# Attention probabilities transposed in 32x32 blocks on VectorE, and the context product as 32-row tiles

## The diff under test

The exponentials are no longer scaled. VectorE transposes them in 32x32 blocks (`dve.transpose` of 128x512), which leaves, in partitions 32a to 32a+31, the keys of every 32-key block for head a of the quartet. So the product with the context contracts over 32 keys at a time: 64 matmuls of 32 rows, four row groups (`a`), each accumulating in a PSUM bank of its own. Each row group needs the context rows in its own partitions: the normalised context is written to DRAM and read back four times, a copy for each band (`NCB`, double buffered). The reciprocal sums also go through DRAM, to be broadcast over the partitions (`RS`), and VectorE multiplies by them when it copies the product from PSUM to `AC`; the scale of the norm moves into `Bm`, and its offset into a term with the null value. ScalarE no longer copies transposed probabilities or `AC`, and normalises all four tiles of the context. Reciprocal roots on VectorE's small chains move to GpSimd as a power of -1/2. The projection moves to the end of its own group, the order of the local attention in the loop changes, and tiles of spent weights hold the first experts.

```diff
-            def probs_T(b, k, t, first=False):          # TensorE
-                ...
-                for q in range(HG):
-                    ins = pe.transpose(pP[t % 2][:, q * P:(q + 1) * P], SM[:, k, q, t * P:(t + 1) * P], ident)
-            def pv(b, k, t, first=False):
-                ...
-                ins = pe.matmul(pA[:, :], NC[:, k, t, :], PT[:, t, :], start=(t == 0), stop=(t == T - 1))
+            def pv(b, k, it, first=False):
+                if not (first and k == 0):
+                    pe.wait_ge(ac_copied, b)
+                pe.wait_ge(bands_ready[k % 2], it * 128 + 64 * (k // 2 + 1))
+                pe.wait_ge(probsT_ready, b * HG + HG)
+                for pb in range(4):
+                    for t in range(T):
+                        m = t * P + N * pb
+                        for a in range(4):
+                            ins = pe.matmul(pO[:, a, 0:P], NCB[N * a:N * a + N, k % 2, pb, t, :],
+                                            PT[N * a:N * a + N, k % 2, :, m:m + N], start=(pb == 0 and t == 0),
+                                            stop=(pb == 3 and t == T - 1))
+                ins.then_inc(pv_ready, 1)
...
+            def probs_T(b, k):                          # VectorE
+                if not isinstance(b, int) or b >= 2:
+                    dve.wait_ge(pv_ready, b - 1)
+                for q in range(HG):
+                    dve.wait_ge(exp_done, b * (HG + 1) + q + 2)
+                    passed(dve, b)
+                    dve.transpose(PT[:, k % 2, q, :], SM[:, k % 2, q, :]).then_inc(probsT_ready, 1)
             def sums(b, k):
-                dve.wait_ge(exp_done, (b + 1) * (HG + 1))
                 link(dve.tensor_tensor(lsum[:, :], rsum[:, k, :], pn[:, k, :], ALU.add))
-                link(dve.reciprocal(rinv[:, k, :], lsum[:, :]))
-                for q in range(HG):
-                    dve.tensor_scalar(SM[:, k, q, :], SM[:, k, q, :], rinv[:, k, q:q + 1], None,
-                                      ALU.mult).then_inc(probs_normed, 1)
+                link(dve.reciprocal(RV[:, k, 0:HG], lsum[:, :]))
...
+                dve.transpose(RT[:, N * k:N * k + N], RV[:, k, :]).then_inc(rinv_ready, 1)
+            def copy_ac(b, k, it, reads=None):
+                dve.wait_ge(pv_ready, b + 1)
+                dve.wait_ge(rs_landed[k % 2], 16 * (k // 2 + 1) + it * 32)
...
+                dve.tensor_tensor(AC[:, :, N * k:N * k + N].rearrange("p (q a) i -> p a q i", a=4),
+                                  pO[:, :, 0:P].rearrange("p a (q i) -> p a q i", q=HG),
+                                  RS[:, k % 2, :].rearrange("p (a q i) -> p a q i", a=4, q=HG), ALU.mult).then_inc(ac_copied, 1)
...
+            def keep_ctx(b):                            # SyncE's DMA queue
+                sp.wait_ge(ctx_normed, b + 1)
...
+                sp.dma_start(bands_dram[b % 2], NC[:, b % GB, :, :].rearrange("p t c -> p (t c)")).then_inc(ctx_kept, 16)
+            def load_bands(b):
+                sp.wait_ge(ctx_kept, 16 * b + 16)
+                if b >= 2:
+                    sp.wait_ge(pv_ready, b - 1)
+                for a in range(4):
+                    sp.dma_start(NCB[N * a:N * a + N, b % 2, :, :, :].rearrange("j g t c -> j g (t c)"),
+                                 bands_dram[b % 2].rearrange("(g j) x -> j g x", g=4)).then_inc(bands_ready[b % 2], 16)
+            def keep_rinv(b):
...
+            def load_rs(b):
+                sp.wait_ge(rinv_kept, 64 * b + 64)
...
             def body(it, first=False, last=False):      # TensorE
                 for k in range(GB):
...
                         scores(b + 2, (k + 2) % GB, it + (k + 2) // GB, range(0, 2))
...
+                    pv(b, k, it, first)
...
                         scores(b + 2, (k + 2) % GB, it + (k + 2) // GB, range(2, HG))
```

More of the change, by code:

```diff
@@ L158, in perceiver @@
         QK = sb("QK", [P, GB, H, N])
-        SM = sb("SM", [P, GB, HG, M])
-        PT = sb("PT", [P, T, M])
+        SM = sb("SM", [P, 2, HG, M])
+        PT = sb("PT", [P, 2, HG, M])
+        NCB = sb("NCB", [P, 2, 4, T, C])
+        RV = sb("RV", [P, GB, N])
+        RT = sb("RT", [P, P])
         AC = sb("AC", [P, H, P])
@@ L220, in perceiver @@
         gp2 = sb("gp2", [P, G])
-        gwT = sb("gwT", [E, G * P])
+        gwT = xnT[0:E, :]
         b1g = sb("b1g", [P, E, 2])
         b1v = sb("b1v", [P, E, 2])
-        W1s = [sb(f"W1s{i}", [P, 2, 2, P]) for i in range(EB)]
-        W2s = [sb(f"W2s{i}", [P, 2, C]) for i in range(EB)]
+        spent = [WqT, WkT, WvT, Wv]
+        W1s = [w[:, 0:4, :].rearrange("p (v i) m -> p v i m", v=2) for w in spent]
+        W2s = [w[:, 4:6, :] for w in spent]
         for b in range(0, 2 * (E - EB), 2):
@@ L229, in perceiver @@
             W2s.append(CTX[:, b + 1, 0:2, :])
-        hs, hv, hT = ([SM[:, 2 * i + j // 2, j % 2 * 2:j % 2 * 2 + 2, :] for i in range(2)] for j in range(3))
+        hs, hv = ([SM[:, i, 2 * j:2 * j + 2, :] for i in range(2)] for j in range(2))
+        hT = [PT[:, 0, 2 * i:2 * i + 2, :] for i in range(2)]
         pS = [ps("pS0"), ps("pS1")]
-        pP = [ps("pP0"), ps("pP1")]
-        pA, pC = ps("pA"), ps("pC")
+        pO = ps("pO", (P, 4, 512))
+        pP, pA, pC = [pO[:, 0, :], pO[:, 1, :]], pO[:, 2, :], pO[:, 3, :]
         pM = [ps("pM0"), ps("pM1")]
@@ L322, in _ @@
             sp.dma_start(Wo[:, :, :], wo.rearrange("(k p) c -> p k c", p=P)).then_inc(ld_wo, 16)
-            sp.dma_start(Wv[:, :], wv).then_inc(ld_wv, 16)
-            for g in range(1, G):
+            sp.dma_start(Wv[:, :, :], wv.rearrange("c (k p) -> c k p", p=P)).then_inc(ld_wv, 16)
+            load_ctx(GB, 2 * GB, ld_ctx[1])
+            for b in range(2):
+                keep_ctx(b)
+                load_bands(b)
+            load_mask(1)
+            for g in range(2, G):
                 load_ctx(GB * g, GB * (g + 1), ld_ctx[g])
                 load_mask(g)
+            keep_rinv(0)
+            load_rs(0)
+            keep_ctx(2)
+            load_bands(2)
             sp.dma_start(ROWS[:, :, :], rows.broadcast_to([P, 3, C])).then_inc(ld_rows, 16)
@@ L331, in _, with load_expert @@
             sp.dma_start(B2[:, :], b2).then_inc(ld_loc, 16)
[L332 to L335, removed]
+            def load_expert(e):
                 sp.dma_start(W1s[e][:, :, :, :], w1[e]).then_inc(ld_e[e], 16)
                 sp.dma_start(W2s[e][:, :, :], w2[e]).then_inc(ld_e[e], 16)
+            for b in range(B):
+                if b == 1:
+                    sp.wait_ge(vb_copied, 1)
+                    for e in range(EB):
+                        load_expert(e)
+                if b + 1 < B:
+                    keep_rinv(b + 1)
+                if b + 3 < B:
+                    keep_ctx(b + 3)
+                if b + 1 < B:
+                    load_rs(b + 1)
+                if b + 3 < B:
+                    load_bands(b + 3)
+                if b + 3 == 2 * GB - 1:
+                    for e in range(EB, E):
+                        load_expert(e)
             most = G - 1
@@ L381, in out_norm, with x1_norm, ffn_inv @@
                 link(pool.tensor_tensor(y1[:, :], y1[:, :], ROWS[:, 1, :], ALU.add))
-                pool.tensor_tensor(xr, xr, y1[:, :], ALU.add).then_inc(x1_ready, 1)
+                pool.tensor_tensor(x1[:, :], xr, y1[:, :], ALU.add).then_inc(x1_ready, 1)
+            def x1_norm(g):
+                pool.wait_ge(x1_moments, g + 1)
+                passed(pool, g)
+                link(pool_rsqrt(pool, link, cn_v, minus_half, xrs[:, 0:1], xmv[:, 0:1, 1], 1e-5, 1))
+                pool.tensor_scalar(xg[:, :], x1[:, :], xmv[:, 0, 0:1], xrs[:, 0:1], ALU.subtract,
+                                   ALU.mult).then_inc(local_normed, 1)
+            def ffn_inv(p):
+                groups = PASS[p][0]
+                g0, n = groups[0], len(groups)
+                pool.wait_ge(ffn_moments, p + 1)
+                pool_rsqrt(pool, link, cn_v, minus_half, xrs[:, g0:g0 + n], xmv[:, g0:g0 + n, 1], 1e-5,
+                           n).then_inc(ffn_inv_ready, 1)
             pool.wait_ge(ld_mask[0], 16)
@@ L387, in _ @@
             ctx_inv(2, 1)
[L389 to L392, removed]
             def wait_masks():
@@ L396, in wait_masks, with body @@
                     pool.wait_ge(ld_mask[g], 16)
[L398 to L406, removed]
+            def body(it, first=False, last=False):
+                for k in range(GB):
+                    b = it * GB + k
+                    if not (last and k > 0):
+                        if first and k == 1:
+                            wait_masks()
+                        next_mask(b + 3, (k + 1) % 2)
+                    if k == 0 and not first:
+                        out_norm(it - 1)
+                    if k < 2 and not last:
+                        ctx_inv(2 * k, it * 2 + 2 + k)
+                    if k == 0 and not first:
+                        x1_norm(it - 1)
+            next_mask(2, 0)
             body(0, first=True)
@@ L413, in _ @@
```

(139 more changed lines are left out.)

235 lines of the change are left out of this document (101 added, 134 removed).

## What the kernel has to compute

```python
# cross attention: b=16, n=32 queries, m=512 context rows, 128 channels, 16 heads of 64
xn, cn = ln(x), ln(context)
q = heads(xn @ Wq);  k, v = heads(cn @ Wkv)
k, v = with one null key and value ahead
sim  = where(mask, (q * 16 ** -0.5) @ k.T, -max)
attn = softmax(sim)                     # over 513 keys
out  = ln(concat_heads(attn @ v) @ Wo)
x = x + out
x = x + local_attention(ln(x))          # windows, 16 heads of 8
x = x + moe(ln(x))                      # 8 experts, top 2
```

## Where the time went without the edit

| what | value |
|---|---|
| median of 3 runs | 295.69 us (294.9 to 295.86) |
| the profiled execution | 295.1 us, span 293.3 us |
| busy over the span: TensorE, VectorE, ScalarE, GpSimd | 259.1, 206.8, 183.9, 54.1 us |
| busy between 110 and 160 us: TensorE, VectorE, ScalarE | 47.91, 38.12, 36.20 of 50 us |
| busy between 60 and 110 us: TensorE, VectorE, ScalarE | 49.48, 33.65, 35.24 of 50 us |
| DMA share 0 to 20, 20 to 40, 110 to 160 us | 0.97, 0.61, 0.00 |
| chain that ended last | TensorE 68%, VectorE 15%, ScalarE 8% |

### Its profile

The page is one execution under the profiler, slowest core; times in us unless marked ns, Lnnn a source line. Parts: engine busy times, 40 slices in busy tenths (PEclk is TensorE's granted clock), DMA queues, the critical chain, the costliest instruction groups (busy, mean ns, idle before and its releaser), DMA issues.

```text
span 293.3 us, 5462 instructions
## 1 busy us (share of the span) xinstructions
PE 259.1 (88%) x1570; PEld 170.8 (58%) x1570; DVE 206.8 (71%) x810; ACT 183.9 (63%) x421; POOL 54.1 (18%) x167
## 2 busy tenths in 40 slices
PE   0879489999999999989999997999798997999884
PEld 0764246757558576444856644585454746566784
DVE  1958778756668688786868778675844685778855
ACT  0554353867775777886576887657764386575673
POOL 2300702632011623210261321002000020000000
PEclk9999969999999999999999999999999999999998
DMA  7999300000005100000000000000000000000001
GB/s 199 337 385 376 115 0 1 4 0 0 0 2 179 37 3 1 1 2 0 0 0 0 0 0 0 0 2 1 0 3 0 0 2 1 0 2 0 2 1 36
DMA packets 11286, 12.42 MB, mean 42 GB/s; under 512 B 888, under 2 KB 7552, under 8 KB 11264
## 3 DMA queue, kind: packets, MB, share of 16 engines
q1 hardware_dynamic: 9184, 11.11, 11.4%
q10 hardware_dynamic: 2080, 1.05, 1.3%
HBM read 11.90 MB, written 0.26 MB: 41 GB/s over the span
## 4 chain that ended last, share of the span: by engine, by line
PE 68%; DVE 15%; ACT 8%; issue 5%; DMA 2%; POOL 1%; ACTq 0%; SPq 0%; DVEq 0%
PE pS L703 18%; PE pA L719 17%; PE pP L712 8%; PE pM L681 5%; PE pC L760 5%; PE pC L692 2%; DMA VEC<-vec_dram 2%; PE pA L912 1%; PE pC L649 1%; DVE SM L1053 1%; PE pM L789 1%; DVE SM L1254 1%; PE pP L899 1%; PE pS L890 1%; PE pS L899 1%
## 5 line engine op out<-in xcount | busy, mean ns | idle before, releaser
L703 PE MATMUL pS<-cnT,QK 128*128 128x512 f32 x128 | 62.4, 611 | 3.4 <-DVE mrow L1053 1.4
L1053 DVE CUSTOM_DVE_ANT_0 SM<-pS,MB 128x512 f32<-128x512 f32 x64 | 44.0, 691 | 28.1 <-PE pS L703 27.8
L719 PE MATMUL pA<-PT,NC 128*128 128x512 f32 x128 | 62.3, 598 | 0.0
L445 ACT ACTIVATE SM<-SM,negm 128x512 f32<-128x512 f32 x64 | 45.3, 712 | 0.0
L453 ACT COPY PT<-pP 128x512 f32<-128x512 f32 x64 | 36.0, 591 | 11.0 <-PE pP L712 10.8
L712 PEld LDWEIGHTS pP<-CON,SM 128*128 128x128 f32 x256 | 30.6, 141 | 20.3 <-issue 16.8
L712 PE MATMUL pP<-CON,SM 128*128 128x128 f32 x256 | 38.5, 274 | 1.6 <-ACT PT L453 1.6
L703 PEld LDWEIGHTS pS<-cnT,QK 128*128 128x128 f32 x128 | 23.1, 194 | 28.5 <-issue 18.7
L1072 DVE TENSOR_SCALAR SM<-SM,rinv 128x512 f32<-128x512 f32 x64 | 28.1, 502 | 0.6
L470 ACT ACTIVATE AC<-pA,VEC 128x512 f32<-128x512 f32 x16 | 12.4, 773 | 25.7 <-PE pA L719 25.7
L719 PEld LDWEIGHTS pA<-PT,NC 128*128 128x128 f32 x128 | 21.1, 190 | 11.8 <-issue 9.3
(11 more groups left out here) (200 smaller groups left out, 423.3 us busy)
## 6 DMA issues: line engine op xcount, KB each, us to landing
CTX<-ctx_in_dram SPq DMA_DIRECT2D x3, 1024.0 KB, 10.4
CTX<-ctx_in_dram SPq DMA_DIRECT2D x2, 512.0 KB, 7.9
MK<-mask_dram SPq DMA_DIRECT2D x4, 256.0 KB, 9.6
W1s<-w_dram SPq DMA_DIRECT2D x4, 256.0 KB, 7.2
CTX<-w_dram SPq DMA_DIRECT2D x4, 256.0 KB, 3.4
WqT<-wqT_dram ACTq DMA_DIRECT2D x1, 512.0 KB, 5.4
WkT<-wkT_dram ACTq DMA_DIRECT2D x1, 512.0 KB, 8.4
WvT<-wvT_dram SPq DMA_DIRECT2D x1, 512.0 KB, 9.7
```

Source lines behind the costliest of these rows:

```text
L445: act.activation(SM[:, k, q, :], SM[:, k, q, :], ACT.Exp, bias=negm[:, k, q:q + 1], scale=SCALE, accum_out=rsum[:, k, q:q + 1]).then_inc(e ...
L703: pe.matmul(pS[q % 2][:, :], QK[:, k, 4 * q:4 * q + 4, :].rearrange("p h i -> p (h i)"), cnT[:, k % 2, :], start=True, stop=True).then_inc ...
L719: ins = pe.matmul(pA[:, :], NC[:, k, t, :], PT[:, t, :], start=(t == 0), stop=(t == T - 1))
L1053: ins = dve.tensor_tensor_reduce(SM[:, k, q, :], pS[q % 2][:, :], MB[:, k % 2, :], 1.0, -BIG, ALU.add, ALU.max, mrow[:, k, q:q + 1])
```

## On the chip

The changed kernel takes 318.4 us (median of 4, 313.4 to 320.5) against 295.7 us; the forecast was 281 us.

A forecast was written before the change was run, and what follows sets the result against it. TensorE sets the pace at 11.5 us a batch; with TensorE and VectorE near 9.5, 10.5 was expected, 16 us less over 16 batches: 295.7 - 16 + 2 - 1 = 281 us, between 267 and 300; 0.68 faster.

The forecast's parts named there:

- two new trips over DRAM that have a whole batch's time to land: Attention loop: TensorE and VectorE, near 9.5 us each, hand batches over through these trips; 10.5 us a batch expected.
- the moved local attention: Local attention's new order in the loop: the prediction named no cost for it.
- the tail: End of the kernel: a shorter tail gives about 1 us back, against about 2 us of extra DMA at the start.
- TensorE's saving: Attention loop: 2.4 us of transposes and 3.9 of old product go, 4.6 come; TensorE falls from 11.5 to about 9.8.
- the rival: New context product: 128 weight loads in sequence take 6.7 us, 0.4 more than removed; kernel about 303 us; slower 0.27.
- VectorE rise to 9.4 us a batch: Attention loop: from 8.8 us, less scalings and normalisation steps, plus four block transposes and a product copy of about 0.7.

## Looking back

### Why the prediction was wrong

**The main cause.** The change made the kernel slower by three new waits of its program order, and not by the tiles or transposes it brought in. With two of them taken away (the reciprocal sums' trip over DRAM left out, the transpose of the local rows placed behind the context product) the kernel took 302.5 us instead of 318.4; with the third as well (in the loop's last group, the local attention ahead of the last copy of the product) 296.5 us. As ratios to the kernel before, 1.068 became 1.020 and then 1.001 (0.998 to 1.004): the loss is gone. Leaving out the trip also leaves out its traffic and the division by the right sums; the vector multiplication that carries the division stays.

**The step that failed: "two new trips over DRAM that have a whole batch's time to land".** The trip of the context bands had that time: no product in the loop of the changed kernel waited for its bands. The trip of the sums had not. Its DMAs stand in one queue, in program order, behind the 1 MB band loads, which wait for the product of the batch before, and in two batches behind expert weights too. From there it took 1.75 us to issue the bands, 4.5 to 5.1 us to land 2 KB behind them, and 3.0 to 5.5 us for the broadcast. VectorE waited 16.3 us for it in five batches, up to 7.7 us, and TensorE behind VectorE. With the trip alone left out the kernel took 308.6 us. With the sums issued ahead of the bands it took 312.4 us: VectorE no longer waited for sums, but near the end a product waited 3.9 us for its bands. A run with the sums on a queue of their own was not made.

**A term put at nothing: the moved local attention.** The forecast spoke of transposes, products and copies, and gave the new order of the local attention no price. Its row transpose had stood behind the product of its batch; the change put it ahead, where it closes a chain of two norms over VectorE and GpSimd. TensorE waited 13.4 us for it in three groups. With this transpose alone placed behind the product again the kernel took 309.3 us. Likewise the tail was forecast 1 us shorter and came out 8.2 us longer: the softmax of the local attention stood behind the last copy, and the experts' norm behind that. With that softmax alone moved ahead of the copy the kernel took 313.3 us. About half of the tail's excess, 4.3 us, stays even with all three waits taken away; the loop, 2.2 us shorter than before the change, covers part of it.

**What the waits cost beyond themselves.** TensorE's granted clock in the loop fell from 1.00 to 0.93. After a wait of 6.4 us for the local rows it was at the lower of its two levels (1.2 GHz), and the context product that followed took 5.2 us instead of 3.85. With the waits gone the clock was 0.98.

**TensorE's saving: the mechanism held, the size was too large and did not reach the end.** The forecast took 6.3 us a batch off TensorE for the old transposes and product and gave 4.6 back for the new product. The new product takes 3.85 us, better than forecast, and the rival, weight loads one after another at 6.7 us, did not come true: 128 loads took 3.66 us. The Trainium skill's page "TensorEngine Tiling (Array Packing)", section Key Properties, says that different tiles can execute weight loads and matmuls in parallel; the trace agrees, with 29 ns a load in sequence where one record lasts 203 ns. But the removal was over-sized: busy times of groups were added, and these overlap. The chain of waits of the kernel before has them in sequence:

```profile
222.26 0.44 PE pP L712 x4
222.70 0.86 PE pA L719 x2
```

Four transposes take 0.44 us and the two records of one old product 0.86 us, so a batch gave back 4 x 0.44 + 4 x 0.86 = 5.2 us. The saving is 1.4 us by that count, where the forecast had 1.7. With the three waits gone TensorE's busy time fell by less, from 143.6 / 13 = 11.0 to 136.2 / 13 = 10.5 us a batch, and its idle time rose from 6.4 to 13.8 of 150 us, so a batch still took 11.5 us, where the forecast had 10.5. Part of the difference is the clock: the unchanged score tiles took 51.0 us for 100 records in place of 45.3 for 96, and four of them right after a wait of 2.5 us for the local rows, at a granted clock of 0.59, took 3.0 us in place of 1.9.

**What stays open.** Why that last saving did not shorten the loop was not settled, and so neither was whether 10.5 us a batch can be reached. The waits left on TensorE with the three waits gone are many and short: 4.7 us for the copies of the transposed context, which the next score tiles follow at once, 4.6 us for the local rows, 3.0 for the local softmax, 2.8 for the copy of the product. The idea that the softmax chain on VectorE and ScalarE had lost its slack was tried by placing score tiles and masks ahead of the product, and the kernel went from 302.5 to 328.8 us. That shows only that this order is worse.

**VectorE and ScalarE.** The forecast had VectorE rise to 9.4 us a batch (its terms sum to 9.3). The terms were priced about right, block transposes 0.68 us and copy 0.69 us, and with the waits gone VectorE was busy 110 of 150 us, 8.5 us a batch, and ScalarE 78 us: neither sets the pace by its busy time.

### What to carry to other kernels

When a change moves work between engines, follow every wait that its new program order creates, on the DMA queue too: here a small transfer behind a large one that waits inherited that wait, and landed late behind the large one. A rare instruction that moves ahead of the main product, or work that moves behind the last one, can cost more than the operations that the change is about. Count what removed instructions took in sequence, by the chain or by the spacing in the timeline, and not by a group's busy time, where records overlap.

### What the runs showed of the hardware

- 64 float32 products of 32 rows by 128 columns, four row groups in turn, took 3.85 us, 30 ns for each of 128 records, while one record lasted 289 ns on average.
- The transfers of the reciprocal sums, four of 512 bytes a batch, had landed 5.2 to 6.1 us after the first was issued where they stood behind band loads. In a run that issued them ahead of the bands it was 2.1 to 3.1 us from 60 us on, but for one batch with 6.5 us, where expert weights had been issued ahead of them. In the changed kernel the last batch, with no band load ahead, took 2.1 us.
- GpSimd's power of -1/2 took 1.67 us for 128x8 elements and 0.58 us for 128x1; the longer one stood in the chain to the local rows' transpose.
